# Start of the attention reordered, context loads split, and turned scores and products with V issued in pairs of units

**Profile.** How to read it: one execution, slowest core, us unless ns; L and a number is a source line. 1 busy time by engine, 2 the same in 40 slices (tenths; PEclk the granted TensorE clock), 3 DMA queues, 4 the chain that set the end, 5 groups by cost and what they waited for, 6 DMA issues and landing times.

```text
span 217.9 us, 4469 instructions
## 1 busy us (share of the span) xinstructions
PE 183.5 (84%) x1723; PEld 106.5 (49%) x1723; DVE 125.3 (58%) x301; ACT 97.2 (45%) x213; POOL 93.0 (43%) x159
## 2 busy tenths in 40 slices
PE   0951989896299999999999999899899896989991
PEld 0521655454145555655554565565556553446740
DVE  6384577654128656665755764756952523588843
ACT  5735432735027457267457456546546434012200
POOL 6648963572007257146326606706022283101750
PEclk9997599999769999999999999999999588899999
DMA  6966770599904895801810830620540044920210
GB/s 176 259 171 156 180 198 0 161 279 288 225 10 105 243 269 126 221 3 50 218 45 5 218 93 3 164 51 6 170 129 2 5 125 137 264 67 23 73 55 21
DMA packets 18301, 27.20 MB, mean 125 GB/s; under 512 B 3824, under 2 KB 13401, under 8 KB 18040
## 3 DMA queue, kind: packets, MB, share of 16 engines
q1 hardware_dynamic: 15736, 23.66, 41.5%
q0 software_dynamic: 864, 2.07, 3.1%
q10 hardware_dynamic: 1680, 1.19, 1.9%
HBM read 10.03 MB, written 5.06 MB: 69 GB/s over the span
## 4 chain that ended last, share of the span: by engine, by line
PE 63%; ACT 9%; DMA 8%; DVE 8%; issue 3%; SPq 3%; POOL 2%; ACTq 1%; DVEq 0%; POOLq 0%
PE pv L508 12%; PE stp L492 11%; PE sc L480 8%; DMA k<-parts_k 4%; PE pj L435 4%; DMA x_sb<-in_x 4%; PE pj L596 3%; PE misc L543 3%; ACT parts_k L728 3%; PE stp L423 3%; ACT kf L734 3%; PE pj L454 2%; PE pj L440 2%; DVE nmax L917 2%; PE pj L459 2%
## 5 line engine op out<-in xcount | busy, mean ns | idle before, releaser
L917 DVE TENSOR_REDUCE nmax<-sc 112x1 f32<-112x375 f32 x128 | 66.9, 544 | 46.6 <-PE sc L480 45.1
L829 ACT ACTIVATE prob<-stp 128x448 f32<-128x448 f32 (+1 forms) x96 | 52.3, 545 | 61.0 <-PE stp L492 59.6
L480 PE MATMUL sc<-k,q 128*112 128x375 bf16 x128 | 39.7, 343 | 8.3 <-DMA k<-parts_k 6.1
L508 PE MATMUL pv<-prob,v_sb 128*32 128x112 f32 (+1 forms) x768 | 39.5, 280 | 3.8 <-issue 3.0
L492 PE MATMUL stp<-q,k 128*128 128x112 bf16 x384 | 36.5, 219 | 0.4 <-DVE early L909 0.4
L492 PEld LDWEIGHTS stp<-q,k 128*128 128x128 bf16 x384 | 21.1, 100 | 17.8 <-issue 17.8
L508 PEld LDWEIGHTS pv<-prob,v_sb 128*32 128x32 f32 (+1 forms) x768 | 15.7, 110 | 27.8 <-issue 17.0
L480 PEld LDWEIGHTS sc<-k,q 128*112 128x112 bf16 x128 | 15.7, 132 | 14.6 <-DMA k<-parts_k 6.2
L1179 POOL CAST mparts<-nmax 112x16 bf16<-112x16 f32 x8 | 1.6, 196 | 48.6 <-DVE nmax L917 48.6
L1163 POOL TENSOR_TENSOR kf<-kf,parts_k 128x375 f32<-128x375 f32 x14 | 12.6, 897 | 22.4 <-ACT kf L734 22.4
L435 PE MATMUL pj<-ctx_sb,wk_sb 128*128 128x375 f32 x32 | 15.3, 578 | 7.9 <-DMA wk_sb<-in_wk 5.8
(11 more groups left out here) (140 smaller groups left out, 257.1 us busy)
## 6 DMA issues: line engine op xcount, KB each, us to landing
k<-parts_k SPq DMA_DIRECT2D x48, 187.5 KB, 3.3
early<-in_wT SPq DMA_DIRECT2D x8, 256.0 KB, 3.6
slots<-empty SPq DMA_DIRECT2D x8, 224.9 KB, 4.2
ctx_sb<-slots SPq DMA_DIRECT2D x8, 224.9 KB, 4.5
ctx_sb<-in_ctx SPq DMA_DIRECT2D x4, 375.0 KB, 4.1
ctx_sb<-in_ctx SPq DMA_DIRECT2D x1, 1500.0 KB, 8.1
q<-parts_q SPq DMA_DIRECT2D x12, 112.0 KB, 5.0
q<-parts_q SPq DMA_DIRECT2D x6, 168.0 KB, 3.6
```

Of the source, the lines that this page charges most:

```text
L480: pe.matmul(sc[h % 2][0:NQ, 0:NK], q_heads(b)[:, h, :], k6_flat[:, b % KR, h * NK:(h + 1) * NK], start=True, stop=True).then_inc(s_sc, 1)
L508: mm = pe.matmul(pv[32 * j:32 * j + 32, g * NQ:(g + 1) * NQ], v_sb[0:kn, b % VR, v_block(c, 4 * g + j), :], prob[0:kn, n % 3, j * NQ:(j + ...
L829: nc.scalar.activation(prob[0:kn, n % 3, :], stp[n % 2][0:kn, 0:4 * NQ], ACT.Exp, scale=SCALE).then_inc(s_p, 1)
L917: nc.vector.tensor_reduce(nmax[:, b % 2, h:h + 1], sc[h % 2][0:NQ, 0:NK], axis=AX.X, op=ALU.max, negate=True).then_inc(s_max, 1)
```

**Timings so far.**

| what | value |
|---|---|
| median of 3 runs (lowest, highest) | 220.85 us (220.11, 221.9) |
| profiled execution, its span | 219.81 us, 217.9 us |
| busy PE, DVE, ACT, POOL | 183.5, 125.3, 97.2, 93.0 us |
| PE busy from 95 to 147.5 us | 50.32 of 52.50 us |
| PE busy from 42 to 60 us | 11.39 of 18.00 us |
| first matmuls of the logits of two batches in a row | at 101.90 and 119.43 us, 17.53 us apart |
| SyncE's queue: rows of q of group 2, context of batches 4 to 7 (1500 KB), keys of batch 2 | issued from 41.63, at 45.52, from 46.22 us |
| granted TensorE clock, 0 to 12, 12 to 24, 24 to 42, 42 to 60, 60 to 75 us | 1.00, 0.81, 0.94, 0.92, 0.87 |

**Task.**

```
x = x + tanh(g_xattn) * attention(layernorm(x), ctx, ctx)     # softmax over 375 keys, Wq Wk Wv Wo with biases
x = x + tanh(g_ffn) * routed_experts(layernorm(x))            # top expert, capacity 112, times its probability
```

**Modification.** Scores, turned scores and products with V keep their offsets, but for every batch except the last two units of turned scores are issued in one step and the two units of products with V in the next. The V of batch 0 is projected ahead of the loop, into the score banks; the query products of group 1 go into the loop's first steps. K of batch 2 is projected in steps 0 to 2 and its rows are laid at step 13, ahead of the rows of q of group 2. The context is loaded batch by batch. ScalarE issues the first row of maxima. Two-head steps of the scores are 2 to 4 in place of 3 to 5.

```diff
 TURN = 12
 S_AT = 0
-HEADS = ((0,), (1,), (2,), (3, 4), (5, 6), (7, 8), (9,), (10,), (11,), (12,), (13,), (14, 15))
+HEADS = ((0,), (1,), (2, 3), (4, 5), (6, 7), (8,), (9,), (10,), (11,), (12,), (13,), (14, 15))
 K_AT, K_STEPS = -12, 3
-KE_AT = (-10, -9)
-KSPLIT_AT = (-9, -8)
+KE_AT = (-10, -8)
+KSPLIT_AT = (-9, -7)
...
+CTX_AT = -22
...
+def units_at(s, offset):
+
+
+    if not (found := at(s, offset)):
+        return []
+    b, n = found
+    if b == B - 1:
+        return [(b, n)]
+    return [(b, n), (b, n + 1)] if n % 2 == 0 else []
+
+
+def k_at(s, offset, third, length=1):
+
+
+    if 0 <= s - third < length:
+        return 2, s - third
+    found = at(s, offset, length)
+    return found if found and found[0] > 2 else None
+
+
 def v_at(s, offset, length):
 
     found = at(s, offset, length)
-    if found and found[0] == B - 1:
+    if found and found[0] in (0, B - 1):
         found = None
     late = at(s, offset + V_LATE, length)
...
-        s_ctx = [sem(f"ctx_{n}_loaded") for n in ("0", "1", "2", "3", "4_to_7")]
+        s_ctx = [sem(f"ctx_{b}_loaded") for b in range(B)]
...
-            def load_ctx(n, lo, hi):
-                sp.dma_start(ctx_sb[:, lo:hi, :, :], ctx[:, lo:hi, :, :]).then_inc(s_ctx[n], 16)
+            def load_ctx(b):
+                sp.dma_start(ctx_sb[:, b, :, :], ctx[:, b, :, :]).then_inc(s_ctx[b], 16)
...
             lay_k(0)
             lay_q(0, parts=(2,))
+            load_ctx(2)
             lay_k(1)
-            load_ctx(2, 2, 3)
             lay_q(1)
             for s in range(END):
-                if found := at(s, MROW_AT, 1):
+                if (found := at(s, MROW_AT, 1)) and found[0] > 0:
                     b, _ = found
                     sp.wait_ge(s_mrows, b + 1)
                     sp.dma_start(q_heads(b)[MAXROW:MAXROW + 3 * STEP:STEP, :, :], mrows[:, :])\
                       .then_inc(s_mrow, 16)
-                if s == MROW_AT:
-                    load_ctx(3, 3, 4)
+                if s == 12:
                     sp.dma_start(wo_sb[:, :, :], wo).then_inc(s_wo, 16)
                     sp.dma_start(bo_sb[:, :], bo.partition_broadcast(NQ)).then_inc(s_bo, 16)
                     sp.dma_start(wg_sb[:, :, :], wg).then_inc(s_wg, 16)
+                if found := k_at(s, LAY_AT, 13):
+                    lay_k(found[0])
+                if s == 13:
+                    load_ctx(3)
                     lay_q(2)
-                    load_ctx(4, 4, 8)
-                if (found := at(s, LAY_AT, 1)) and found[0] > 1:
-                    lay_k(found[0])
-                if s == 18:
+                if (found := at(s, CTX_AT, 1)) and found[0] > 3:
+                    load_ctx(found[0])
+                if s == 30:
...
                     if b == 1:
                         pe.wait_ge(s_krest, n + 1)
-                    if b >= 2:
+                    if b == 2:
+                        pe.wait_ge(s_kf, n + 1)
+                    if b > 2:
                         pe.wait_ge(s_ve, 2 * (b - 2) + n + 1)
...
+                bank = sc if b == 0 else pj
                 half = D // 2
                 kn = CHUNKS[2][1]
-                if n < 2:
+                if n < 2 and b > 0:
                     newest = min(b + 1, B - 1)
                     pe.wait_ge(s_kf, 2 * (newest - 1) + n + 1)
-                    pe.matmul(pj[n][:, half:half + D], keys(n, slice(0, 128), 0), wv_sb[:, 0, :],
+                if n < 2:
+                    pe.matmul(bank[n][:, half:half + D], keys(n, slice(0, 128), 0), wv_sb[:, 0, :],
                               start=True, stop=False)
...
-                if H * b + h >= 2:
+                if H * b + h < 2:
+                    pe.wait_ge(s_ve, h + 1)
+                else:
...
             turn_xn(1)
-            for m in range(2):
-                project_q(1, m)
+            pe.wait_ge(s_wv, 16)
+            for n in range(V_STEPS):
+                project_v(0, n)
 
             for s in range(END):
-                if (found := at(s, T_AT)):
+                for found in units_at(s, T_AT):
                     scores_T(*found)
                 if (found := at(s, S_AT)):
                     for h in HEADS[found[1]][:1]:
                         scores(found[0], h)
-                if (found := at(s, K_AT, K_STEPS)) and found[0] > 1:
+                if found := k_at(s, K_AT, 6, K_STEPS):
                     project_k(*found)
-                if (found := v_at(s, V_AT, V_STEPS)):
-                    if found == (0, 0):
-                        pe.wait_ge(s_wv, 16)
+                if found := v_at(s, V_AT, V_STEPS):
                     project_v(*found)
-                if s in (1, 12):
-                    turn_xn(2 if s == 1 else 3)
+                if s in (0, 1):
+                    project_q(1, s)
+                if s in (2, 10):
+                    turn_xn(2 if s == 2 else 3)
                 if s in (4, 5):
                     project_q(2, s - 4)
-                if s in (14, 15):
-                    project_q(3, s - 14)
+                if s in (12, 13):
+                    project_q(3, s - 12)
...
-                if found := at(s, PV_AT):
+                for found in units_at(s, PV_AT):
                     probs_v(*found)
...
                 act.wait_ge(s_v, 2 * b + 2)
-                leave(v_sb[:, b % VR, 24 * c:24 * c + 24, 0:HD],
-                      pj[c][:, 0:24 * HD].rearrange("p (k d) -> p k d", d=HD), s_ve)
+                if b == 0:
+                    kn = CHUNKS[2][1]
+                    nc.scalar.activation(v_sb[0:kn, 0, 24 * c:24 * c + 8, 0:HD],
+                                         sc[c][0:kn, 0:8 * HD].rearrange("p (k d) -> p k d", d=HD), ACT.Copy)
+                    leave(v_sb[:, 0, 24 * c + 8:24 * c + 24, 0:HD],
+                          sc[c][:, 8 * HD:24 * HD].rearrange("p (k d) -> p k d", d=HD), s_ve)
+                else:
+                    leave(v_sb[:, b % VR, 24 * c:24 * c + 24, 0:HD],
+                          pj[c][:, 0:24 * HD].rearrange("p (k d) -> p k d", d=HD), s_ve)
...
-            for m in range(2):
-                k_hi(0, m)
-            for m in range(2):
-                k_mid(0, m)
             def lay_first_q(part):
 
                 for j in range(len(Q_PART)):
@@ -802,7 +833,11 @@
                            .then_inc(s_qlaid[0], 16)
 
             for m in range(2):
+                k_hi(0, m)
+            for m in range(2):
                 q_hi(0, m)
+            for m in range(2):
+                k_mid(0, m)
             act.wait_ge(s_qzero[0], 1)
             act.wait_ge(s_qhi, 2)
             lay_first_q(0)
...
             lay_first_q(1)
-            for m in range(2):
-                k_hi(1, m)
-                k_copy(1, m)
             leave_xnT(1)
-            for m in range(2):
-                q_hi(1, m)
-            for m in range(2):
-                q_mid(1, m)
+            k_hi(1, 0)
+            k_copy(1, 0)
+            for c in range(2):
+                leave_v(0, c)
+            k_hi(1, 1)
+            k_copy(1, 1)
...
             for s in range(END):
-                if found := at(s, T_AT):
-                    b, n = found
+                for b, n in units_at(s, T_AT):
                     kn = CHUNKS[n % NCH][1]
                     act.wait_ge(s_st, UNITS * b + n + 1)
                     nc.scalar.activation(prob[0:kn, n % 3, :], stp[n % 2][0:kn, 0:4 * NQ],
                                          ACT.Exp, scale=SCALE).then_inc(s_p, 1)
                 for m in range(2):
-                    if (found := at(s, KE_AT[m], 1)) and found[0] > 1:
+                    if found := k_at(s, KE_AT[m], 8 + m):
                         k_hi(found[0], m)
                         k_copy(found[0], m)
...
-                if s in (5, 15):
+                if s in (1, 5, 13):
                     for m in range(2):
-                        q_hi(2 if s == 5 else 3, m)
...
+                    if b == 0:
+
+                        act.wait_ge(s_mrows, 1)
+                        act.dma_start(q_heads(0)[MAXROW:MAXROW + 3 * STEP:STEP, :, :], mrows[:, :])\
+                           .then_inc(s_mrow, 16)
...
             for m in range(2):
+                q_rest(0, m)
+            for m in range(2):
                 k_lo(0, m)
-            for m in range(2):
-                q_rest(0, m)
+            normalise(1, 3)
             dve.wait_ge(s_x[2], 16)
             statistics(3, 6)
             statistics(6, 8)
             normalise(3, 6)
-            for m in range(2):
-                q_rest(1, m)
...
-            pool.wait_ge(s_xn, 3)
             zeros_in_q(3)
+            nc.gpsimd.memset(v_sb[:, :, :, HD:32], 1.0).then_inc(s_vones, 1)
...
-            for m in range(2):
-                q_lo(1, m)
-            normalise(6, 8)
-            nc.gpsimd.memset(v_sb[:, :, :, HD:32], 1.0).then_inc(s_vones, 1)
...
-                    if (found := at(s, KSPLIT_AT[m], 1)) and found[0] > 1:
```

(38 more changed lines are left out.)

**After the run.** Change in run time: -5.2%.

The kernel after the change took 211.78 us (median of 10 runs, 207.88 to 213.97), the kernel before 221.0 us (median of 10): 9.2 us less. The ratio 0.948 (95% interval 0.943 to 0.954, about 11 us less) is that of the fast runs alone, which after the change are three of the ten. The execution shown here took 211.03 us (span 209.1 us, against 217.9).

The account below looks back on a forecast made before the run. The prediction took three places of TensorE's queue to set the time: the start, the wait before batch 2, and the nearly always busy batches. It summed 2 + 8 + 6 - 1 = 15 us saved, hence 205.5 us, range 199 to 213.

Parts of the forecast that it names:

- The start, 2 us: Kernel start: batch 0's scores no longer wait for group 1's query products; 2 us of the 3.35 us saved.
- The wait before batch 2 with its slow stretch, 8 us: Before batch 2: keys made and laid earlier remove TensorE's 6.08 us idle and about 2 us of slow work.
- Pairing, 6 us saved and 1 us of new waiting: Products with V: 0.15 us saved per pair, 42 pairs, 6 us; waiting around exponentials 0.2 us per batch, 1 us in all.
- The strongest way to a slower kernel: Exponentials delayed by key evictions stall TensorE 0.5 us at 42 pairs, 21 us, giving 226 us; chance of slower 0.03.

**Why the time fell inside the forecast range while the sum behind it was wrong in three places.**

The main cause of the measured gain is what SyncE's queue issued between 41 and 50 us. In the kernel before, the key rows of batch 2 were issued there behind six transfers of query rows and one context load of 1500 KB:

```profile
41.63 3.84 SPq L334 DMA_DIRECT2D q<-parts_q  x6
45.52 0.60 SPq L324 DMA_DIRECT2D ctx_sb<-in_ctx  x1
46.22 3.86 SPq L346 DMA_DIRECT2D k<-parts_k  x6
```

The last of them was issued at 49.44 us and used 9.22 us later, at 58.70, with the DMA engines at a busy share of 1.06 between; TensorE idled 6.08 us and then ran slow. With that queue alone thinned out in the kernel before (key rows first, contexts one batch at a time, other transfers later), it took 211.97 us against 220.02, a ratio of 0.963: 8 of the 9 to 11 us.

The account by one traced execution of each kernel, from the landmark at which TensorE turns a batch's maxima (the 48-row product, step 13 of the batch), from batch 0's to batch 7's:

| kernel | from, to (us) | between | step |
|---|---|---|---|
| before | 37.89, 162.94 | 125.05 | |
| before, SyncE's queue thinned out | 38.28, 155.05 | 116.77 | -8.28 |
| all moves but the steps of the scores and of K's eviction; thin queue, no pairs | 37.61, 154.57 | 116.96 | +0.19 |
| with those steps too | 38.05, 150.36 | 112.31 | -4.65 |
| and pairs | 36.01, 150.35 | 114.34 | +2.03 |
| and the change's own queue order (the kernel after) | 36.01, 154.71 | 118.70 | +4.36 |

The lines of the first two rows:

```profile
37.89 0.23 PE L533 MATMUL misc<-ident_b,mparts 112*48 112x112 bf16 x1
...
162.94 0.23 PE L533 MATMUL misc<-ident_b,mparts 112*48 112x112 bf16 x1
```

```profile
38.28 0.23 PE L535 MATMUL misc<-ident_b,mparts 112*48 112x112 bf16 x1
...
155.05 0.23 PE L535 MATMUL misc<-ident_b,mparts 112*48 112x112 bf16 x1
```

The sum is -6.35 us. Ahead of the first landmark the kernel after gains 1.88 us (37.89 to 36.01), behind the last 0.57 us (54.96 to 54.39): together 8.80 us, the difference of the two profiled spans, 217.9 and 209.1.

**The start, 2 us: right for the first score, not shown for the time.** Scores of batch 0 were to start without waiting for the query products of the next group; the first came 2.64 us sooner. The first landmark came 1.88 us sooner (37.89 to 36.01) in the traced execution, and as early in one more; both had a granted clock of 1.00 from 20 to 24 us. In the four other traced executions with the new start and a clock of 0.54 to 0.76 there, it stood at 37.61 to 38.56 us, between 0.28 us sooner and 0.67 us later than in the kernel before (clock 0.50). The new start also does more ahead of the landmark: the last third of K of batch 2 and the query products of group 3 stood behind it before.

**The wait before batch 2 with its slow stretch, 8 us: right in size, half right in cause.** It measured 8.28 us. The prediction named two means: keys made a batch earlier, and laid ahead of a context load that was now one batch long. The first was not needed: with K of batch 2 left where it was, the thin queue removed the wait. Order alone was not enough in the execution traced: with the key rows merely put first, the kernel took 215.76 us, and TensorE waited 5.03 us for the maxima of batch 1, issued at once but used 8.91 us later, with the DMA engines at a share of 1.06.

**Pairing, 6 us saved and 1 us of new waiting: this is the step that failed.** The saving was sized well. Per steady batch TensorE's busy time is 16.62 us with single units and 15.78 with pairs, 0.14 us per pair against 0.15 estimated. The Trainium skill (TensorEngine Tiling (Array Packing), Key Properties) says that changing the tiling mode drains TensorE; the saving agrees with that, since a pair enters and leaves the narrow products once where two units did so twice, 0.53 us for two units against 0.33 each. No run shows that the drain is what was saved. The waiting was mis-sized: 0.2 us per batch was forecast, for ScalarE's exponentials, and idle time rose from 0.02 to 1.45 us, for VectorE (0.7 us for reductions, 0.7 for the turn of the finished products). Scores now come in bunches between blocks of about one us (0.53 for the products, 0.40 for the turned scores), and there are only two banks for them: TensorE waits for a reduction, and VectorE turns the finished products only behind the reduction issued ahead of them, and so late. So pairs made the steady batch 0.58 us longer (16.65 to 17.23). With the reductions over half the keys the paired batch fell to 16.61 us, so about 0.6 us of it hang on their length; the waits left were VectorE's as well. Pairs with the old steps of the scores were not run, so what pairing is worth there is open.

**Not in the sum: the steps of the scores and of K's eviction.** The steps with two heads came one step earlier and the eviction and split of K's second half one step later, which the prediction passed over. These two shorten the steady batch by 0.88 us (17.53 to 16.65): TensorE had waited 0.47 us per batch at the logits, for ScalarE busy with K, and 0.26 us ahead of the first product with V. With only these steps put back, the batch was 17.53 us again. How far that carries into the total is less sure, as one of the four executions with them put back took 208.85 us, the others about 212.

**Not in the sum: a wait that the moves themselves made.** The query rows of group 3 now stand right before eight clears on SyncE's queue; the maxima of batch 2, ready at 69.0 us, were issued at 71.32 into DMA engines with a busy share of 0.98, and TensorE waited 2.10 us. The batch took 21.57 us instead of 17.22. Issuing both later removed this; the kernel took 207.65 us against 211.78. Its ratio is 0.945 against 0.948, which the intervals don't tell apart; the 4.36 us are what one traced execution of each shows, and what the wait costs in executions without a trace is not known.

So by the medians 6 us too much were forecast (15 against 9.2), because a gain of 5 was in truth a loss of 2 and a wait of 4 was not seen, while a gain of nearly 5 was not seen either. That the time still fell inside 199 to 213 us is in part luck: the unseen gain of 4.65 us and the unseen wait of 4.36 us nearly cancel. (The forecast's own sum, 220.85 - 15, gives 205.85 us; it stands as 205.5.) The strongest way to a slower kernel was put at ScalarE's exponentials; no wait of TensorE for them shows in the paired steady batch.

What stays open: the clock early in the run differed between executions (1.00 from 12 to 52 us in the two paired kernels that kept full reductions; 0.90 to 0.97 from 12 to 42 us and 0.83 from 42 to 52 us in the three with single units; with pairs and the shorter reductions 0.85 and 0.91 from 12 to 24 and 24 to 42 us). Pairing did not make it: the clocks parted before 24 us and the first paired work stands at 39.64 us, and with the shorter reductions the low clock came with pairs too. Whether it is chance was not tried. It makes the +2.03 us of pairing a low figure; over the last five batches, at full clock, pairing costs 2.62 us (81.88 against 79.26).

**What to carry to other kernels.**

When one engine issues transfers for several consumers, read its queue as a queue: add up the issue times ahead of each transfer that something waits for, and the bytes still in flight when it is issued. Here 22 issues stood in front of one small row that was ready; and when the key rows were put first, the next small row was issued on time and was still used only 8.91 us later, with the DMA engines full. Fewer switches on a full engine are worth nothing if the regrouped order makes its neighbours work in bunches; look for the engine that fed or drained it evenly before, with two banks and an in-order queue. In a diff with many moves, cost the small shifts of step numbers as well: the cheapest two of this one were worth more than its named idea.

**What the runs showed of the hardware that was not expected.**

- In the traced execution a wait of 2.10 us cost about twice its length. Behind it the granted clock was 0.53 from 75.70 to 82.30 us, near the lower of its two levels (1.2 of 2.4 GHz), and 48 matmuls ran where 96 ran in the same window without the wait. The batch took 21.57 us, 17.22 without the wait: 4.35 us.
- Issue time on one queue added up: 15.50 us of issues (4.12, 4.73, 5.16 and 1.49) stood between 55.58 and 71.32 us ahead of one row of maxima of 10.5 KB. The Trainium skill (DMA: Bandwidth & Descriptors, Issuing engines are not separate DMA queues) says that issuing from several engines only saves the issue time, "which is usually small relative to the DMA itself". For this row it was not small: it was issued 2.3 us after it was ready.
- TensorE reached 16.62 busy of 16.64 us in a steady batch with single units; there it waited for nothing. With pairs it was busy 15.78 of 17.23 us.
